# The skip term of a state-space layer: from eight GpSimd operations to one weighted state of each batch on VectorE

**Profile.** How to read it: one execution, slowest core, us unless ns; L and a number is a source line. 1 busy time by engine, 2 the same in 40 slices (tenths; PEclk the granted TensorE clock), 3 DMA queues, 4 the chain that set the end, 5 groups by cost and what they waited for, 6 DMA issues and landing times.

```text
span 205.2 us, 3016 instructions
## 1 busy us (share of the span) xinstructions
PE 197.4 (96%) x994; PEld 160.4 (78%) x994; DVE 181.9 (89%) x265; ACT 93.6 (46%) x151; POOL 155.4 (76%) x106
## 2 busy tenths in 40 slices
PE   7699999999999999999999999999999999999983
PEld 2348788987877888888888888888888888888772
DVE  2889999999998799999999999999999999999962
ACT  2599855654266943434343433434343434433110
POOL 1145999986465689998888697979797979997420
PEclk9999999999999999999999999999999999999999
DMA  6915942333321547655533525163333233200033
GB/s 178 356 46 198 381 141 102 102 104 105 102 45 57 193 134 241 218 165 169 168 141 115 171 80 201 48 232 99 104 86 97 73 94 103 96 25 0 0 105 103
DMA packets 14761, 26.57 MB, mean 129 GB/s; under 512 B 1689, under 2 KB 4186, under 8 KB 14746
## 3 DMA queue, kind: packets, MB, share of 16 engines
q1 hardware_dynamic: 14202, 25.86, 39.2%
q10 hardware_dynamic: 544, 0.52, 0.7%
HBM read 24.93 MB, written 1.18 MB: 127 GB/s over the span
## 4 chain that ended last, share of the span: by engine, by line
PE 92%; DVE 4%; DMA 2%; issue 1%; ACT 0%; DVEq 0%
PE ps L803 45%; PE ps L847 28%; PE ps L857 14%; PE ps L784 2%; PE ps L774 2%; DMA xt<-x 2%; PE ps L763 1%; DVE stats L582 1%; DVE qs L683 1%; PE ps L797 0%; DVE proj L620 0%; PE ps L790 0%; DVE xnT L610 0%; DVE hid L696 0%; DVE xt L708 0%
## 5 line engine op out<-in xcount | busy, mean ns | idle before, releaser
L660 DVE TENSOR_TENSOR_SCAN ps<-ps,bx 128x512 f32<-128x512 f32 x64 | 78.2, 1223 | 0.0
L342 POOL TENSOR_TENSOR bx<-u,bb 128x1024 f32<-128x1024 f32 x31 | 74.3, 2398 | 0.0
L495 ACT ACTIVATE ps<-delta,A 128x512 f32<-128x512 f32 x64 | 44.3, 691 | 59.5 <-DVE hc L669 59.5
L847 PE MATMUL ps<-w_r,hid 128*128 128x256 f32 (+1 forms) x272 | 64.4, 379 | 0.6 <-DVE hid L696 0.6
L356 POOL TENSOR_TENSOR hid<-ag,qs 128x512 f32<-128x512 f32 (+1 forms) x33 | 42.2, 1280 | 25.8 <-DVE ag L689 25.5
L847 PEld LDWEIGHTS ps<-w_r,hid 128*128 128x128 f32 (+1 forms) x272 | 51.2, 189 | 9.8 <-issue 1.8
L803 PE MATMUL ps<-xh,wg_h 128*128 128x512 f32 x132 | 56.1, 425 | 0.3 <-DVE qs L683 0.2
L803 PE MATMUL ps<-xl,wg_h 128*128 128x512 f32 x132 | 52.0, 394 | 0.0
L803 PE MATMUL ps<-xh,wg_l 128*128 128x512 f32 x132 | 52.0, 394 | 0.0
L669 DVE TENSOR_TENSOR hc<-ps,cc 128x512 f32<-128x512 f32 x64 | 44.3, 692 | 2.2
L505 ACT ACTIVATE th<-ps 128x512 f32<-128x512 f32 (+1 forms) x34 | 20.2, 594 | 34.0 <-PE ps L803 33.8
(11 more groups left out here) (74 smaller groups left out, 88.3 us busy)
## 6 DMA issues: line engine op xcount, KB each, us to landing
bb<-rows SPq DMA_DIRECT2D x32, 256.0 KB, 3.8
cc<-rows SPq DMA_DIRECT2D x32, 256.0 KB, 3.5
w_r<-w SPq DMA_DIRECT2D x17, 384.0 KB, 3.4
out<-xt SPq DMA_DIRECT2D x3, 256.0 KB, 2.4
xt<-x SPq DMA_DIRECT2D x1, 512.0 KB, 5.2
xt<-x SPq DMA_DIRECT2D x1, 256.0 KB, 3.2
xt<-x ACTq DMA_DIRECT2D x1, 256.0 KB, 3.7
out<-xt ACTq DMA_DIRECT2D x1, 256.0 KB, 2.2
```

Source lines behind the costliest of these rows:

```text
L342: pool.tensor_tensor(bx[:, s % 2, :, :], u[:, :, tokens(b)], bs[:, None, :].to_broadcast([P, KC, L]), ALU.mult).then_inc(bx_ready, KC)
L495: act.activation(ps[:, DA + kc, :], delta[:, kc, tokens(b)], ACT.Exp, scale=A[:, kc * N + n:kc * N + n + 1]).then_inc(dA_ready, 1)
L660: dve.tensor_tensor_scan(ps[:, DA + kc, :], ps[:, DA + kc, :], bx[:, s % 2, kc, :], 0.0, ALU.mult, ALU.add).then_inc(scanned, 1)
L847: last = pe.matmul(acc(b)[:, j, :], units(hid, k)[:, j * P:(j + 1) * P], w_r[0:rows_used, m % WS, 2 * KC * P:], start=first and j % 2 == 0 ...
```

**Timings so far.**

| what | value |
|---|---|
| time, median of 3 runs | 207.35 us (207.25 to 207.35) |
| time of the profiled execution | 207.37 us |
| its span | 205.2 us |
| PE busy | 197.4 us (96%) |
| DVE busy | 181.9 us (89%) |
| POOL busy | 155.4 us (76%) |
| ACT busy | 93.6 us (46%) |
| share of the chain that ended last | PE 92%, DVE 4%, DMA 2%, issue 1% |
| `skip_mul` on POOL, 4 times | 1298 ns each, first and last start 116.1 and 180.8 us |
| `skip_add` on POOL, 4 times | 1301 ns each, first and last start 126.9 and 191.4 us |
| POOL idle before hid, until DVE's ag | 25.5 us in total |
| granted clock of TensorE | 1.00 |

**Computes.**

```python
# x: (2, 512, 256); 16 states; 8 experts, 2 chosen
xn = layernorm(x)
x_dbl = xn @ W_xproj.T                       # 64 + 16 + 16 columns: delta, Bmat, Cmat
delta = softplus(x_dbl[..., :64] @ W_dt.T + b_dt)
# scan over the 512 positions, for 256 channels x 16 states
h = exp(delta * A) * h + delta * Bmat * xn
y = sum_over_states(h * Cmat) + D * xn       # D: one number for each of the 256 channels
moe = sum_over_chosen(weight_e * (silu(xn @ Wg[e]) * (xn @ Wu[e])) @ Wd[e])
shared = sigmoid(xn @ Wsg) * ((silu(xn @ Sg) * (xn @ Su)) @ Sd)
out = x + y + moe + shared
```

**Patch.** The skip term is added in the layout of the scan, channels on partitions, where D is one scalar of a partition. For state 9 of each batch, `weigh_h` multiplies the state by C in place in PSUM, and a second operation on DVE adds D times the transposed xn and writes the weighted state. PE's transposes then carry it into the output with that state. The two POOL functions, their eight calls and the semaphores between them and `finish` are gone, and D is loaded as 128 x 2 numbers rather than as a row copied to 128 partitions.

```diff
+SKIP = 9
-        dsk = sb("dsk", [P, H])
+        dsk = sb("dsk", [P, KC])
-            sp.dma_start(dsk[:, :], dskip[None, :].to_broadcast([P, H])).then_inc(dsk_in, 16)
+            sp.dma_start(dsk[:, :], dskip).then_inc(dsk_in, 16)
@@ gpsimd
-            def skip_mul(i):
-                t = slice(2 * i, 2 * i + 2)
-                if i == 0:
-                    pool.wait_ge(dsk_in, 16)
-                    pool.wait_ge(xnT_ps, NB)
-                pool.tensor_tensor(xn[:, t, :], xn[:, t, :], dsk[:, None, :].to_broadcast([P, 2, H]), ALU.mult)\
-                    .then_inc(pool_chain, 1)
-
-            def skip_add(i):
-                t = slice(2 * i, 2 * i + 2)
-                pool.wait_ge(pool_chain, i + 1)
-                pool.tensor_tensor(xt[:, t, :], xt[:, t, :], xn[:, t, :], ALU.add).then_inc(skip_ready, 1)
@@ gpsimd, iteration k, after hidden(k)
-                if 17 <= k <= 31 and k % 2:
-                    i = (k - 17) // 4
-                    if k % 4 == 1:
-                        skip_mul(i)
-                    else:
-                        skip_add(i)
@@ vector, weigh_h
-                dve.tensor_tensor(hc[:, s % 2, kc, :], ps[:, DA + kc, :], cc[:, s % 3, :], ALU.mult)\
-                   .then_inc(hc_ready, 1)
+                h, weighted = ps[:, DA + kc, :], hc[:, s % 2, kc, :]
+                if s % N == SKIP:
+                    if s == SKIP:
+                        dve.wait_ge(dsk_in, 16)
+                    link(dve.tensor_tensor(h, h, cc[:, s % 3, :], ALU.mult))
+                    dve.scalar_tensor_tensor(weighted, xnT[half(s // N, kc)], dsk[:, kc:kc + 1], h, ALU.mult, ALU.add)\
+                       .then_inc(hc_ready, 1)
+                else:
+                    dve.tensor_tensor(weighted, h, cc[:, s % 3, :], ALU.mult).then_inc(hc_ready, 1)
@@ vector, finish
-                dve.wait_ge(skip_ready, 2 * NB)
@@ host
-        "dskip": f(L0_attn_D),
+        "dskip": f(L0_attn_D).reshape(KC, P).T,
```

More of the change, by code:

```diff
@@ L142, in build @@
         dve_chain = sem("dve_chain")
-        pool_chain = sem("pool_chain")
         act_chain = sem("act_chain")
@@ L189, in build @@
         y_done = sem("y_done")
-        skip_ready = sem("skip_ready")
         y_final = sem("y_final")
```

**Predicted.** TensorE, its matmuls gapless from 21.66 to 190.17 us, was taken to set the end. POOL 0, first batch's stall +0.33 us, second batch 0: 207.35 + 0.33 = 207.7 us, range 207.2 to 208.4 us.

**Effect.** The kernel now needs 0.53% more time.

| what | before | after |
|---|---|---|
| time, median of 5 runs | 207.25 us (207.24 to 207.35) | 208.38 us (208.32 to 208.41) |
| ratio, 95% interval | | 1.0053 (1.0042 to 1.0064) |
| span of the profiled execution | 205.2 us | 206.1 us |
| DVE busy | 181.9 us | 184.7 us |
| POOL busy | 155.4 us | 145.4 us |

The account below looks back on a forecast made before the run.

Parts of the forecast that it names:

- The removal of POOL's eight operations gives nothing: POOL's eight skip operations: 10.4 us of its 155.4 us, nothing waits for them, so removal gives 0.
- no wait at all is put down to POOL: Whole profile: no wait is put down to POOL, which itself idles for 25.5 us until DVE's ag.
- DVE is delayed by 2 x (0.69 + 0.03) = 1.44 us: State 9's iteration, each batch: two more DVE operations of 0.69 us, each with a 0.03 us gap.
- TensorE stalls by 0.33 us in the first batch: First batch: qs ends at 78.50 us, TensorE starts at 78.64 us in place of 78.31 us.
- No stall in the second batch: Second batch: delayed qs allows a start at 104.55 us, the matmuls start at 105.03 us; cost 0.
- DVE wins back 0.38 us per later iteration: Iterations after the additions: DVE's 0.38 us wait ahead of ag absorbs the delay; in step before the end.
- The strongest way to a slower end: Both batches: delayed hc, ag and hid add stalls, some 0.5 us each, giving 208.7 us; slower had chance 0.40.
- the sum: Whole kernel: 0 for POOL, +0.33 us first batch, 0 second: 207.35 + 0.33 = 207.7 us.

**Why the prediction was right in direction and too small.**

The kernel with the skip term on state 9 took 208.38 us, against 207.25 us before, 1.13 us more. **The main cause is one stall of TensorE of 0.70 us, in iteration 10**: the up projection of iteration 11, which reuses the bank of PSUM that DVE's qs operation (the weighting of `up`) reads, started at 78.77 us in place of 78.07 us, since qs ended at 78.62 us in place of 77.06 us. With the same operations one state earlier the stall was gone and the kernel took 207.67 us; one state later it was 0.22 us and the kernel took 207.83 us. **The second cause, about 0.3 us, is the smaller tile for D**, which moved all tiles behind it in SBUF; with the tile as wide as before the changed kernel took 208.06 us. With both undone it took 207.44 us. The direction was forecast, and so was the wait that costs most; the forecast of +0.33 us was less than a third of what was measured.

Point by point:

1. *The removal of POOL's eight operations gives nothing.* Right. Taken out of the kernel before by themselves, they left it at 207.31 us against 207.31 us (ratio 0.9993 to 1.001). Work of 10.4 us was saved on an engine that nothing waited for there. That no wait at all is put down to POOL was a misreading: TensorE's first matmuls wait 1.3 us for POOL's memset of `warm` at the start, which the change doesn't touch.

2. *DVE is delayed by 2 x (0.69 + 0.03) = 1.44 us.* Somewhat low: 77.94 - 76.38 = 1.56 us, and 1.59 us counted from the first of the operations, which started 0.03 us earlier. Two terms were wrong. The operation that reads D took 0.75 us, not the 0.69 us of another one of its kind. And the next instruction doesn't always start after the end of the one before: in the kernel before qs started 0.61 us after an hc operation of 0.69 us had started, an overlap of 0.08 us, which two of the rows that the forecast went by already show (75.77 and 76.38 us). The in-place multiplication that must be awaited held its successor for 0.74 us, from start to start, and that one the next for 0.66 us; 0.74 + 0.66 - 0.61 = 0.79 us for each half of the channels, twice 0.79 = 1.58 us. The duration of 0.69 us is as the Trainium skill has it ("VectorE: DVE Perf Modes", section "The TRN2 errata"): its formula for an fp32 tensor_tensor add gives 691 ns at 512 elements, and the plain hc multiplications, which read PSUM, show a mean of 691 ns in the kernel after. The same page's section "The DRAIN you can't avoid" reports chained copies for which a semaphore after each cost nothing extra; here the awaited pair takes 0.74 us from start to start and an unawaited one 0.61 us, so the measurement of this case decides. What part of the longer step the awaiting has, and what part the writing in place in PSUM, was not separated.

3. *TensorE stalls by 0.33 us in the first batch.* The wait that sets the end of the stall was right: the engine, the iteration, the operation that is waited for, and the 0.14 us from the end of qs (78.62 us) to the matmul, which measured 0.15 us here and 0.14 us with the term one state later. The size was less than half. Besides the 0.15 us of point 2 the step took the start of the matmul before the change from the chain of waits, 78.31 us. There a matmul starts where the one before it ends. In the timeline the same matmul starts at 78.07 us, 0.24 us earlier, and that is the time by which its bank had to be free. The slack was 1.01 us, not 1.25 us, and 1.59 + 0.14 - 1.01 = 0.72 us, against 0.70 us measured.

4. *No stall in the second batch.* Right: the iteration took 5.40 us. Slack was 2.07 us there against 1.73 us needed. The first batch's iteration had half of it, 1.01 us, because DVE was late against TensorE: before the change it idled for 1.44 us ahead of ag in the iteration before, against 0.38 us in a later one, waiting for ScalarE's th. ScalarE was busy without a pause from 65.45 to 71.43 us, with the softplus of the second batch and two table loads of 1.28 us in it. Two equal additions cost 0.70 us and nothing.

5. *DVE wins back 0.38 us per later iteration.* Right in kind: after the stall ag starts at 78.54, 83.46 and 88.39 us, every 4.92 us while TensorE takes 5.40 us, so that 0.48 us are won back each time. The idle time before one operation was only a part of the reserve.

6. *The strongest way to a slower end: the delayed hc, ag and hid add stalls of their own in both batches, some 0.5 us each.* Half of it happened, and it added nothing. In iteration 10 TensorE's transposes waited for the second half of the weighted state (hc), which was ready at 78.03 us: its weight loads idled for 0.44 us and then ran to 78.50 us. By an estimate from these rows the up projection would have started at about 78.5 us, 0.4 us late, had qs been ready. It waited until 78.77 us for qs, so the two waits overlap, and the later one sets the 0.70 us: by the same estimate a shorter delay of qs alone would have saved at most 0.3 us of it. In the second batch TensorE waited for neither, and ag and hid held it up no longer than before in either batch.

7. *What the sum left out.* D's tile shrank from 256 to 2 columns, a line of the diff that the sum gave no price. Iterations 12 to 31 took 102.66 us in place of 102.47 us. With the tile wide again they took 102.47 us; in the kernel before, with an unused tile of 8 bytes put in and every instruction as it was, they took 102.66 us and the kernel 207.58 us in place of 207.25 us. So the place of the tiles alone costs 0.3 us here; 0.19 us of it lie in iterations 12 to 31; where the rest lies, and why an offset slows the up and gate matmuls, was not found.

The forecast (207.7 us, +0.33 us, a change within 0.2%) therefore missed the size: the stall was put 0.37 us too small, the 0.3 us of the tiles were left out, and a rest of about 0.1 us is no more than the kernel before varies from one set of runs to the next (medians of 207.25 to 207.35 us). 208.38 us lies inside the range given, 207.2 to 208.4 us, by 0.02 us; as a quarter of the change came from the tiles, which the forecast didn't consider, that it lies inside owes something to luck.

**What to carry to other kernels.**

Where one engine is busy without a gap, work that is moved to its neighbour costs what exceeds the slack of the very iteration where it lands, and nothing where the slack is larger (here 0.70, 0.22 and 0 us for the same operations): tabulate for every iteration when the bottleneck engine starts on a buffer and when the neighbour leaves it, take both from the timeline (start to start, not from the chain of waits, whose starts are ends of the predecessors), and put the work where the slack exceeds it; here that was just ahead of a wait of the neighbour. Do so for every buffer that the delayed operations release or fill, since two waits in one stretch overlap and the later one sets the cost. A change that alters the size of a tile moves every later tile; keep the allocation fixed when small effects are compared, and try an unused pad of a few bytes as a control.

**What the runs showed of the hardware.**

- The place of tiles in SBUF changed the pace of TensorE: 8 unused bytes of a partition, ahead of the constants, the scan and gate buffers and the weights, made the kernel 0.33 us slower (ratio 1.0007 to 1.0024) at the same instructions; a shift of 1016 bytes the other way, the same place within 1024 bytes, gave the same 102.66 us for 19 iterations in place of 102.47 us.
- A DVE operation on 128x512 fp32 in place in PSUM took 0.70 us, its awaited successor, with D as the scalar of a partition and one input in SBUF and one in PSUM, 0.75 us; the awaited pair ran 0.74 us from start to start, an unawaited pair 0.61 us.
